# Two attention phases, grouped-query and 16-head, built as one block with one stream of units

**Trace summary.** The page is one execution under the profiler, slowest core; times in us unless marked ns, Lnnn a source line. Parts: engine busy times, 40 slices in busy tenths (PEclk is TensorE's granted clock), DMA queues, the critical chain, the costliest instruction groups (busy, mean ns, idle before and its releaser), DMA issues. The chain is left out here.

```text
span 2765.5 us, 43540 instructions
## 1 busy us (share of the span) xinstructions
PE 2500.5 (90%) x14016; PEld 1595.8 (58%) x14016; DVE 1780.0 (64%) x4225; ACT 1222.4 (44%) x3453; POOL 832.0 (30%) x1251
## 2 busy tenths in 40 slices
PE   5589999999999999997189999999999998599997
PEld 3265666666666666654055555555555554488886
DVE  3458777878787878886346778778687776121221
ACT  1235444444444444453145666666665654111111
POOL 0044444444343444431013434343333332000000
PEclk8799999999999999999589999999999988799998
DMA  8612222222122222222400121322212201721110
GB/s 304 195 65 85 77 92 77 100 77 89 70 91 70 89 77 77 77 85 96 160 31 13 70 92 51 115 87 76 93 43 78 85 32 67 311 83 39 66 65 35
DMA packets 103073, 248.11 MB, mean 90 GB/s; under 512 B 19800, under 2 KB 23896, under 8 KB 98048
## 3 DMA queue, kind: packets, MB, share of 16 engines
q1 hardware_dynamic: 102768, 245.22, 24.6%
q10 hardware_dynamic: 80, 0.08, 0.0%
HBM read 164.99 MB, written 84.49 MB: 90 GB/s over the span
## 5 line engine op out<-in xcount | busy, mean ns | idle before, releaser
L340 POOL TENSOR_SCALAR mha_w<-mha_w,mha_rs 128x128 f32<-128x128 f32 (+3 forms) x512 | 348.8, 693 | 622.7 <-DVE mha_rs L295 622.4
L340 POOL TENSOR_SCALAR gqa_w<-gqa_w,gqa_rs 128x128 f32<-128x128 f32 (+3 forms) x512 | 329.1, 649 | 674.2 <-DVE gqa_rs L295 673.6
L327 ACT ACTIVATE gqa_w<-bank,gqa_nmax 128x128 f32<-128x128 f32 (+3 forms) x512 | 270.3, 528 | 526.8 <-DVE gqa_nmax L282 526.1
L327 ACT ACTIVATE mha_w<-bank,mha_nmax 128x128 f32<-128x128 f32 (+3 forms) x512 | 270.4, 528 | 311.7 <-DVE mha_nmax L282 303.4
L282 DVE TENSOR_REDUCE mha_nmax<-bank 128x1 f32<-128x128 f32 (+3 forms) x512 | 246.5, 482 | 223.8 <-PE bank L234 222.5
L282 DVE TENSOR_REDUCE gqa_nmax<-bank 128x1 f32<-128x128 f32 (+3 forms) x512 | 245.9, 482 | 192.2 <-PE bank L234 191.2
L1490 PE MATMUL bank<-mha_h,mha_wqkv 128*128 128x512 f32 x768 | 236.0, 424 | 63.7 <-DVE mha_wqkv L1625 63.7
L815 PE MATMUL bank<-mlp_h,mlp_w 128*128 128x512 f32 (+1 forms) x1056 | 248.8, 392 | 23.9 <-DMA mlp_w<-w_work 22.8
L246 PE MATMUL bank<-all_ident,mha_w 128*128 128x128 f32 x1280 | 241.3, 291 | 6.7 <-ACT mha_pt L310 2.9
L230 PE MATMUL bank<-mha_kt,mha_qt 32*128 32x256 f32 (+3 forms) x1024 | 238.6, 496 | 2.8 <-ACT mha_w L327 2.4
L815 PEld LDWEIGHTS bank<-mlp_h,mlp_w 128*128 128x128 f32 (+1 forms) x1056 | 197.2, 187 | 69.2 <-issue 24.7
(11 more groups left out here) (182 smaller groups left out, 4060.5 us busy)
## 6 DMA issues: line engine op xcount, KB each, us to landing
gqa_h<-h_work SPq DMA_DIRECT2D x16, 2048.0 KB, 7.9
mlp_w<-w_work SPq DMA_DIRECT2D x11, 1536.0 KB, 22.2
gqa_x<-x_work SPq DMA_DIRECT2D x16, 1024.0 KB, 5.3
x_work<-gqa_x SPq DMA_DIRECT2D x16, 1024.0 KB, 4.6
mha_h<-h_work SPq DMA_DIRECT2D x8, 2048.0 KB, 7.9
h_work<-mha_ln_hh SPq DMA_DIRECT2D x32, 512.0 KB, 3.1
mlp_h<-h_work SPq DMA_DIRECT2D x5, 2048.0 KB, 10.4
w_work<-gqa_lut_w SPq DMA_DIRECT2D x16, 528.0 KB, 3.1
```

The costliest lines, as they stand in the source:

```text
L327: act.activation(self.w[:, u % self.WR, 0:n * P], self.scores(u)[:, 0:n * P], ACT.Exp, bias=self.nmax[:, k:k + 1], accum_out=self.sums[:, ...
L340: pool.tensor_scalar(w, w, self.rs[:, k:k + 1], 1.0, ALU.mult, ALU.mult).then_inc(self.s_norm, 1)
```

**Timings so far.**

| what | before |
| --- | --- |
| median of 3 runs | 2758.29 us |
| profiled execution, its own time | 2767.22 us |
| its span in the trace | 2765.5 us |
| TensorE (PE) busy | 2500.5 us, 90% |
| VectorE (DVE) busy | 1780.0 us, 64% |
| ScalarE (ACT) busy | 1222.4 us, 44% |
| GpSimd (POOL) busy | 832.0 us, 30% |
| mean granted TensorE clock | 0.949 of full |

**Computes.**

```python
h = _layernorm(x) * (1 + ca) + sa
x = x + ga * _L0_attn_ref(h, ...)      # grouped-query: 32 heads of 64, 8 key heads, RoPE, causal
h = _layernorm(x) * (1 + cb) + sb
x = x + gb * _L0_ffn_ref(h, ...)       # 16 heads of 32, causal, "recycled" weights
# (layer 1)
h = _layernorm(x) * (1 + ca) + sa
x = x + ga * _L1_attn_ref(h, ...)      # 16 heads of 32, mask the other way round
h = _layernorm(x) * (1 + cb) + sb
x = x + gb * _L1_ffn_ref(h, ...)       # gate, up, down: weights looked up in 16 values
```

```python
s_std, s_rec = jnp.sqrt(jnp.clip(w_std, 1e-08, None)), jnp.sqrt(jnp.clip(w_rec, 1e-08, None))
col_scale = jnp.concatenate([repeat(s_std, Ds), repeat(s_std, Ds), ones(C), repeat(s_rec, r), repeat(s_rec, r)])
fused = x @ (Wa * col_scale[None, :])
use_ra = (w_rec > THRESHOLD)[None, :, None, None]
q_tail, k_tail = jnp.where(use_ra, K_low, Q_low), jnp.where(use_ra, Q_low, K_low)
```

**Modification.** "gqa" and "mha" become one block, "att", with one stream of units: 512 grouped units, then `GAP = 10` steps without new scores, then 512 units of 16 heads. The buffers get fixed addresses, and those of the 16-head part lie over buffers of the grouped part. The recycled weights are loaded (through two raw slots) and split during the last grouped iteration; their output weights in the first 16-head batch. The last output projection, gate and norm of the grouped part take the places that the 16-head batches already have for theirs. The first projections of the 16-head part stand in the ten steps, one job in each. The ring of exponentials (`w_ring`) is 5 for all units; it was 5 in "gqa" and 6 in "mha". All norm columns are loaded at the start of the block. Cut to its core:

```diff
-    def __init__(self, c, bank, its, heads, hd, lower_its, lag, pt_ring, act_takes, consts, w_ring):
...
+    def __init__(self, c, bank, segments, gap, lag, pt, consts, w_ring):
...
+                h = len(self.head_of)
+                place = (h - first) // 2 % ring
+                self.slot.append(place)
+                self.prev.append(used.get((place, h % 2)))
+                used[place, h % 2] = h
+                self.head_of.append((n % G, hd, lower, act_takes, len(self.group)))
...
+        elif i == 0 and h * TT >= self.first:
+            self.new_slot(eng)
...
-def build_gqa(nc, c, bank, consts, w, lookup, h_dram, x_dram, mod_dram, next_norm):
+def build_attention(nc, c, bank, consts, w, rec_srcs, mha_srcs, lookup, h_gqa, h_heads, x_dram, gate_row, next_norm):
...
+    GAP = 10
+    HEADS = GQA + GAP
...
+    wq = at("wq", 0, [P, 2, KT, QC], F32R)
...
+    m_wqkv = at("m_wqkv", 0, [P, 2, KT, 3 * D], F32R)
+    m_kt = at("m_kt", 49152, [P, KT, S])
+    m_vsum = at("m_vsum", 57344, [P, D])
+    m_room = at("m_room", 49152, [P, 4608])
+    m_qt = at("m_qt", 60416, [P, KT, S])
...
+    fl = Flow(c, bank, [(ITS, HC, HD, True, (1, 2, 3), 2), (B, MH, MD, True, (1, 3, 4), 3), (B, MH, MD, False, (1, 3, 4), 3)],
+              GAP, 4, pt, consts, 5)
...
-    norm = NormFlow(c, [bank[6], bank[7]] * 2, ident, res.x, raw_q, raw_kv.rearrange(
-        "p (s k) n -> p s (k n)", s=2), *next_norm, slots=1)
...
+    norm = NormFlow(c, None, ident, res.x, None, None, *next_norm, hh=hh, rows=B + NB)
+    norm.single = B - 1
+
+    def third_pair(eng):
+
+        eng.wait_ge(fl.s_pv, ITS * KT)
+        eng.wait_ge(norm.s_t, KT * (B - 1))
+
+    fl.new_slot = third_pair
+
...
+    O_AT, LAST_O_AT = (17, 21, 25, 29), (18, 20, 22, 24)
...
+    gates = {}
+    for r in range(ITS - 1):
+        for t in range(TT):
+            gates[STEPS * (r + 1) + ((20, 24, 28, 32) if r < ITS - 2 else (21, 23, 25, 27))[t]] = (r, t)
...
+    JOBS = (("q", 3), ("k", 3), ("o", 0), ("o", 1), ("o", 2), ("o", 3), ("q", 0), ("k", 0), ("v", 0),
+            ("q", 1), ("k", 1), ("v", 1), ("v", 2), ("q", 2), ("k", 2), ("v", 3))
+    PARTS = MSTEPS // len(JOBS)
+    AHEAD = JOBS.index(("q", 0))
...
+    def batch(it, kind, n):
+
+        if kind == "o":
+            return it - 1 if 0 <= it <= NB else None
+        b = it if n == 3 and kind != "v" else it + 1
+        return b if 0 <= b < NB else None
...
+                if it == ITS - 1:
+
+                    rec.sp_vectors(sp)
+                    hold(sp, s_tr, NT * ITS, fl.s_tick)
+                    hold(sp, fl.s_scores, STEPS * it, fl.s_tick)
+                    rec.sp_raw(sp, 0)
+                    rec.sp_raw(sp, 1)
...
+                    for k in range(rec.RING, KT):
+                        hold(sp, rec.s_lo, k - rec.RING + 1, fl.s_tick)
+                        rec.sp_raw(sp, k)
...
+                    hold(sp, res.s_y, TT * it, fl.s_tick)
+                    sp.dma_start(m_h[:, :, :, :].bitcast(F32), h_heads(0)).then_inc(s_mh, 16)
+            rec.sp_raw_p(sp)
...
+            act.wait_ge(norm.s_cols, 16 * (B + NB))
...
+                if gap_at(step):
+                    take(-1, AHEAD + gap_at(step) - 1)
...
+                    if gi == ITS - 1 and gs == SQRT_AT:
+                        rec.act_sqrt(act)
+                    k, z = divmod(gs - SCALE_AT, 4)
+                    if gi == ITS - 1 and 0 <= k < KT and z == 3:
+                        rec.act_hi(act, k)
...
+                    if it == 0 and 0 <= s - O_SPLIT_AT < KT:
+                        if s == O_SPLIT_AT:
+
+                            act.wait_ge(res.s_y, TT * ITS)
+                        rec.act_o(act, s - O_SPLIT_AT)
...
+                    if gi == ITS - 1:
+                        if gs == VECTORS_AT:
+                            rec.dve_vectors(dve)
+                        k, z = divmod(gs - SCALE_AT, 4)
+                        if 1 <= k <= KT and z == 0:
+                            rec.dve_split(dve, k - 1)
+                        if 0 <= k < KT and z == 0:
+                            rec.dve_scale(dve, k)
+                        if 0 <= k < KT and z == 1:
+                            rec.dve_parts(dve, k)
+                        if 0 <= k < KT and z == 2:
+                            rec.dve_join(dve, k)
...
-    fl = Flow(c, bank, NB, NH, HD, B, 4, 6, (1, 3, 4), consts, 6)
...
-            ld.act(act)
-            act.wait_ge(norm.s_cols, 16 * NB)
...
-            ld.dve(dve)
...
+                    o_, w_ = (ot[:, (ITS - 1) % 2], wo) if b < 0 else (m_ot, m_wo)
...
+                if gap_at(step) is not None:
+                    for k in range(KT):
+                        heads_side(-1, AHEAD + gap_at(step), k)
+                if it is not None:
+                    heads_side(it, s // PARTS, s % PARTS)
...
+    RING = 2
...
+    def sp_raw(self, sp, k):
+        sp.dma_start(self.raw[:, k % self.RING, :], self.Wa[k * P:(k + 1) * P, :]).then_inc(self.s_raw[k], 16)
...
+    def act_hi(self, act, k):
+        act.wait_ge(self.s_sc, k + 1)
+        act.activation(self.wqkv[:, 0, k, 0:2 * D], self.qk.rearrange("p w h e -> p (w h e)"), ACT.Copy).then_inc(self.s_hi, 1)
+        act.activation(self.wqkv[:, 0, k, 2 * D:3 * D], self.raw[:, k % self.RING, self.KE:self.VE], ACT.Copy).then_inc(self.s_hi, 1)
...
+    def dve_scale(self, dve, k):
+        NH, R, DS = self.NH, self.R, self.DS
+        if k == 0:
+            dve.wait_ge(self.s_sq, 1)
...
+        low = self.low(k)
+        dve.tensor_tensor(low[0], low[0], b_rec, ALU.mult)
+        self.link(dve, dve.tensor_tensor(low[1], low[1], b_rec, ALU.mult))
...
+    def dve_parts(self, dve, k):
+        low = self.low(k)
+        b_use = [self.use[:, z, :, None].to_broadcast([P, self.NH, self.R]) for z in range(2)]
+        for z in range(2):
+            dve.tensor_tensor(self.part[:, 2 * z, :, :], low[1 - z], b_use[0], ALU.mult)
+            ins = dve.tensor_tensor(self.part[:, 2 * z + 1, :, :], low[z], b_use[1], ALU.mult)
+        self.link(dve, ins)
+
+    def dve_join(self, dve, k):
+        for z in range(2):
+            ins = dve.tensor_tensor(self.qk[:, z, :, self.DS:self.HD], self.part[:, 2 * z, :, :], self.part[:, 2 * z + 1, :, :], ALU.add)
+        ins.then_inc(self.s_sc, 1)
+
+    def dve_split(self, dve, k):
+        dve.wait_ge(self.s_hi, 2 * k + 2)
+        dve.tensor_tensor(self.wqkv[:, 1, k, 0:2 * D], self.qk.rearrange("p w h e -> p (w h e)"),
+                          self.wqkv[:, 0, k, 0:2 * D].bitcast(F32), ALU.subtract)
...
+    def dve_o(self, dve, k):
+        dve.wait_ge(self.s_ohi, k + 1)
+        dve.tensor_tensor(self.wo[:, 1, k, :], self.raw_p[:, k, :], self.wo[:, 0, k, :].bitcast(F32),
+                          ALU.subtract).then_inc(self.s_olo, 1)
...
-        phase("gqa", build_gqa, bank, consts, (A["wqT"], A["wkT"], A["wvT"], A["woT"], A["cos"], A["sin"]),
-              (A["lut"], A["idx"], w_pieces), h_d, x_d, mod_d[0], (row(0), 3, lambda b: h2_d[b]))
-        phase("mha", build_heads, bank, consts, (A["Wa"], A["Wp"], A["w_std"], A["w_rec"]),
-              (A["Wq"], A["Wk"], A["Wv"], A["Wo"]), (A["lut"], A["idx"], w_pieces, N_PIECES // 2),
-              lambda r: h2_d[r] if r < B else h_d[r - B], x_d, gate_row,
-              (norm_row, 0, lambda r: h_d[r] if r < B else h2_d[r - B]))
...
+        phase("att", build_attention, bank, consts, (A["wqT"], A["wkT"], A["wvT"], A["woT"], A["cos"], A["sin"]),
+              (A["Wa"], A["Wp"], A["w_std"], A["w_rec"]), (A["Wq"], A["Wk"], A["Wv"], A["Wo"]),
+              (A["lut"], A["idx"], w_pieces), lambda b: h_d[b], lambda b: h2_d[b] if b < B else h_d[b - B], x_d, gate_row,
+              (norm_row, 0, lambda q: h_d[q % B] if B <= q < 2 * B else h2_d[q % B]))
```

More of the change, by code:

```diff
@@ L138 @@
     PAIR = 5 * S
-    def __init__(self, c, bank, its, heads, hd, lower_its, lag, pt_ring, act_takes, consts, w_ring):
[L141 to L144, removed]
-        self.ident, self.ident_b, self.mask_lower, self.mask_upper, self.last_col, self.row_fix = consts
[L146 to L152, removed]
+    new_slot = None
+    def __init__(self, c, bank, segments, gap, lag, pt, consts, w_ring):
+        self.LAG, self.WR, self.GAP = lag, w_ring, gap
+        self.bank, self.pt = bank, pt
+        self.ident, self.ident_b, self.mask_lower, self.mask_upper, self.last_col, self.row_fix = consts
+        self.head_of, self.group = [], []
+        self.slot, self.prev, used, ring, first = [], [], {}, None, 0
+        for its, heads, hd, lower, act_takes, slots in segments:
+            G = P // hd
+            if slots != ring:
+                ring, first = slots, len(self.head_of)
+            for n in range(its * heads):
+                h = len(self.head_of)
[4 more added lines that the diff above has]
+                self.head_of.append((n % G, hd, lower, act_takes, len(self.group)))
+                if n % G == G - 1:
+                    self.group.append((h - G + 1, G, hd, lower))
```

(82 more changed lines are left out.)

846 lines of the change are left out of this document (429 added, 417 removed).

**Outcome.** Change in run time: -2.4%.

The kernel after took 2692.16 us, the median of 4 runs (2690.97 to 2701.42), against 2759.81 us for the kernel before in the runs beside it. The ratio is 0.9762, with a 95% interval of 0.9734 to 0.9791: 67.7 us, or 2.4%, faster. Run once more later on one chip with a kernel before of 2757.53 us, it took 2691.88 us, a ratio of 0.9767 (0.9753 to 0.9780); that is the measure for the experiments. The 82 us of the prediction were too many; the time is inside its range.

What follows compares the result with a forecast made beforehand. It took the kernel to be bound by a hole between two phases and, on both sides, by TensorE. The terms -108 + 14 + 16 - 6 + 2 = -82 us gave 2676 us, range 2655 to 2708 us.

Steps and rivals of the forecast that it cites:

- main cause: Between last grouped and first 16-head scores: removing the line of drain, weight wait and loads takes 108 us off the path.
- The mis-sized term: Last grouped iteration: 20.5 us of VectorE's weight work moves in, 9.7 us are idle there; charged 14 us.
- The gap between the phases: Last grouped to first 16-head scores: ten projection jobs 29.2 us, last values product 3.9, transposes and last steps about 4.
- +16 us of moved products and transposes: First 16-head batch, TensorE nearly full: last output projection about 11 us and two norms' transposes about 5 us move in.
- -6 us of clock: First 16-head batch: granted clock 0.90, next batch 1.00; without the idle stretch ahead, 6 us come back.
- The shorter ring of exponentials: 16-head units: the ring shrinks from six slots to five, costing 2 us.
- The strongest way to the other side: Late raw weights and 0.25 us more in each of 512 16-head steps, 128 us: 2805 us; slower by over 0.5%: 0.04.
- late loads: Raw weights, now in two slots, land late; VectorE stands in order before them and with it the stream; no separate size.

**Why the prediction was right, and where its terms were off.**

The forecast was 2676 us, 82 us faster than before. The kernel took 2692.16 us, 67.7 us faster, ratio 0.9762 (0.9734 to 0.9791). Direction and main cause were right. The gain was overestimated by 14 us, 9 of them in one term, and for another term the amount fits while its reason is not borne out.

**The main cause: the line between the two phases is gone, and most of it was not weight work.** In the kernel before, 146.8 us passed from the last pair of grouped scores to the first 16-head scores, in the kernel after 42.9 us. The forecast put the saving at 108 us; it measured 104.0 us. Of that hole the prediction named one piece, TensorE's wait of 63.7 us for the recycled weights, and the experiments say how much the weights themselves were worth: with their work left out of the kernel before, TensorE still waited 36.0 us, for the end of the phase and the load of h. With the one stream kept, but the weights loaded and made only between the phases, the kernel took 2703.5 us, 54.1 us faster than before, though TensorE then stands still for 27.9 us. With the weight work left out of both kernels they are still 58.6 us apart, against 65.6 us with it. So 54 to 59 us of the gain come from laying the drain of the grouped part (last norms, output projection), the end of the phase and the loads beside running units, taken together, as no run prices them apart; and 7 to 12 us come from making the weights early.

**The mis-sized term: what the moved work costs in the last grouped iteration.** The prediction said that 20.5 us of VectorE's work would enter an iteration in which VectorE had 9.7 us idle, and charged 14 us. VectorE's busy time there did rise by 20.4 us, but the iteration grew by 23.2 us, from 52.6 to 75.8 us. With VectorE's weight work left out it was 60.7 us; with ScalarE's copies and the raw loads away too (the weights made only between the phases), 56.1 us. So 15.1 us go to VectorE's work with its waits, about the charge; some 4.6 us go with the copies and loads, and 3.5 us are left for the rest of the new order in that iteration, and neither of these had been counted. (Two traces of the same kernel differ by 2 us in this iteration, so the two small parts are rough.) Seen from TensorE, only half of the growth is waiting: 12.0 us more idle, and 11.3 us more busy for nine instructions more, as the mean granted clock of the iteration fell from 1.00 to 0.86. In the first trace of after the clock is 1.00 up to the stop of 4.7 us and 0.50 from 1229 to 1233 us, behind it; with the weights made only between the phases the iteration ran at 1.00 again. No term of the prediction had a price for this clock. The reason behind the charge, that VectorE's total work against its idle time decides, did not hold: with 9.6 us of its lookup work taken out of the same iteration instead, the iteration fell by only 2.2 us and the kernel by 2.4 us, and TensorE's idle time in it stayed (16.7 and 16.8 us). That leaves the place of the work in VectorE's order as the likely cause: 3.8 us of weight work in one piece stand ahead of a maximum, and TensorE stops behind it. No run spread the work out, so this isn't shown.

**The gap between the phases: forecast 37 us, measured 42.9 us.** TensorE is busy all 42.86 us, at a mean granted clock of 0.86. By an estimate, 42.86 x 0.86, that is 36.9 us of work at the full clock: the work was counted rightly, the clock was not. In the first trace of after the clock is 0.50 from 1300 to 1310 us, and the first projection of 12 products takes 4.46 us where the next takes 3.00 us. The fall follows a stop of TensorE of 3.20 us. The Trainium skill, in "TensorE: Matmul & The Clock Gate", section "What's actually happening", has the throttled clock as the default that activity releases. The trace agrees: the clock falls to its lower level (0.50, 1.2 GHz) behind a stop, and is at 0.96 on average from 1310 to 1343 us, once the projections run without one. One fall doesn't fit: in the kernel before the clock was at 0.51 from 1440 to 1460 us, with TensorE busy throughout and for the most part ahead of it (the rows stand below).

**The first 16-head batch: forecast +16 us of moved products and transposes and -6 us of clock, measured +9.9 us.** The last output projection and the norms stand there now, 80 instructions of TensorE more (659 against 579), 7.0 us more busy and 2.8 us more idle; the granted clock rose from 0.89 to 0.99. The sum of the two terms fits, but no run prices either alone. And the traces don't bear out the reason given for the second, that the idle stretch ahead of this batch had cost it the clock. With the weights made only between the phases TensorE stood still for 27.9 us, up to 34 us ahead of the batch (63.7 us, up to 29 us ahead of it, in the kernel before), and the same part of the 16-head phase took 115.2 us at a clock of 0.99, as after. In the kernel before the clock was full again from 1398 us on, and it fell only at about 1440 us, with TensorE busy (windows, the clock third from the right):

```profile
1428.00:1440.00 12.00, 11.12 (x57) 6.12 (x56) 11.23 (x31) 7.67 (x24) 6.38 (x9) 1.00 0.48 175
1440.00:1460.00 20.00, 20.00 (x80) 8.48 (x78) 13.20 (x34) 9.18 (x30) 8.52 (x12) 0.51 0.01 1
```

The kernel before without the weight work has such a fall too, from 1412 to 1422 us, behind a start of the batch at 1396 us. What makes the clock fall there is open, so that this loss was gone after is luck, as far as the prediction's reason goes.

**The shorter ring of exponentials: forecast +2 us, nothing of it to be seen.** The 846.2 us that follow in the 16-head phase became 845.9 us. The strongest way to the other side, a little more wait in every 16-head step, with 2805 us, is ruled out by that row. Its other half, late loads, was there as one wait of VectorE of 5.9 us for two vectors, with TensorE stopped for 4.7 us, and one of 0.6 us for the raw weights. With the vectors loaded at the start of the block the kernel took 2691.5 us against 2691.9 us, no difference that the intervals can tell. TensorE was idle for 4.6 us less in that iteration, but VectorE then waited 2.3 us for the raw weights and TensorE's clock there was 0.80 instead of 0.86, with 1.5 us more busy time.

Together: -104.0 + 23.2 + 9.9 - 0.3 = -71.2 us in the traces; the medians of kernels run side by side differ by 65.6 us. The 5.6 us between them lie within what single traces of one kernel differ by (the two of after have spans of 2699.5 and 2687.9 us).

**What to carry to other kernels.**

Where two pipelined phases meet, measure from the last unit of the first to the first unit of the second, and split that stretch into drain, loads and preparation before deciding what to move; here the wait that looked largest, for weights, was the smaller part, and the one stream across the seam, with all that came with it, was worth 54 us even with the weights made late. Work moved into a running stream is not free on an engine that has idle time in sum: a piece delays what stands behind it in that engine's order, and 19 us of it cost 15 us here. Count ScalarE's copies and the transfers with it, and the lower granted clock behind TensorE's short stops: half of the 23 us were longer busy time. Smaller pieces are the next thing to try; no run here did.

**What the runs showed of the hardware.**

TensorE stops for 3.20 us shortly ahead of the last pair of grouped scores, and the profile names no releaser. It is in both traces of after (3.20 and 3.20 us), with the vectors loaded early (3.20), without weight work (3.21) and with the weights made late (3.20); with the smaller lookup it is 1.87 us. It is always ahead of the same values product. In each of the six traces it begins 1.4 us after the 2 MB load of h for the 16-head part was issued (in the first of after, 1294.41 us and 1299.05 - 3.20 = 1295.85 us), and in that trace the load runs at 0.90 of the DMA engines' time from 1296 to 1300 us:

```profile
1290.00:1296.00 6.00, 5.85 (x36) 3.76 (x34) 4.25 (x10) 2.10 (x7) 1.94 (x4) 1.00 0.19 37
1296.00:1300.00 4.00, 0.95 (x4) 0.23 (x4) 3.97 (x9) 0.56 (x2) 0.00 (x0) 0.91 0.90 373
1300.00:1310.00 10.00, 10.00 (x29) 3.55 (x28) 5.61 (x12) 4.42 (x13) 3.96 (x6) 0.50 0.24 95
```

The load can't be the whole cause. Both kernels with two separate phases stop ahead of the same product too, for 1.21 us (the kernel before) and 1.22 us (without weight work), while no transfer runs. In the kernel before:

```profile
1272.80 1.08 PE L267 MATMUL bank<-gqa_pt,gqa_v 128*64 128x512 f32 x4 [1.21 <-issue]
1269.00:1275.00 6.00, 4.79 (x25) 2.36 (x24) 5.86 (x13) 0.57 (x2) 0.00 (x0) 1.00 0.00 0
```

Whether the load makes a short stop longer was not tested; as the load is itself issued by a step of the same stream, the fixed distance of 1.4 us is no proof.

What follows the stop differs. In all six traces the granted clock falls to 0.50 within some 5 us behind it, though TensorE is busy again. Behind the stop of 1.87 us it does so too (8 us at a mean of 0.57); behind the two of 1.2 us it stays at 1.00:

```profile
1293.00:1301.00 8.00, 8.00 (x25) 2.53 (x23) 4.65 (x11) 4.32 (x13) 3.10 (x5) 0.57 0.49 199
1273.00:1283.00 10.00, 9.62 (x45) 4.37 (x41) 7.64 (x15) 4.52 (x14) 3.13 (x5) 1.00 0.15 57
```

(The first row is of the kernel with the smaller lookup, the second of the kernel before.) So in after the stop is followed by a second cost: at 0.50 a values product of 384 columns takes 1.55 us, against 0.87 us at full clock in the iteration before the stop, and 10 us at half the clock come to about 5 us lost, an estimate. That the stop brings the fall about is suggested by this order, not shown.
